# Sums of absolute weights on ScalarE instead of VectorE, and a third pair of gate/up banks

**Profile.** One profiled execution on the slowest core, in us unless ns is written; L12 is line 12 of the kernel. 1 busy time (PEld: TensorE's weight loads), 2 busy tenths in 40 slices (PEclk: granted clock), 3 DMA queues, 4 the chain that ended last, 5 costly groups with the idle time before them and its releaser, 6 DMA issues.

```text
span 10276.3 us, 105510 instructions; the slowest of 8 cores (10211.9 to 10276.3 us)
## 1 busy us (share of the span) xinstructions
PE 5574.4 (54%) x29954; PEld 2935.6 (29%) x29954; DVE 3469.7 (34%) x6817; ACT 2084.9 (20%) x6423; POOL 503.8 (5%) x939
## 2 busy tenths in 40 slices
PE   2221334455555556662163666667667675655757
PEld 1111112233344444442021222223222232222222
DVE  3333444443333333333213333334434333022020
ACT  1211323333333334331000111111111121000000
POOL 0000000000000000000100000000000000111212
PEclk6665555555555555555576888888888888988989
DMA  4334111110100000003633333333333323444444
GB/s 127 113 119 125 44 41 35 36 37 27 32 27 23 28 27 17 24 23 99 153 113 132 100 100 102 97 105 102 101 105 100 105 93 125 128 141 146 121 139 128
DMA packets 367326, 883.62 MB, mean 86 GB/s; under 512 B 44977, under 2 KB 122930, under 8 KB 352306
## 3 DMA queue, kind: packets, MB, share of 16 engines
q1 hardware_dynamic: 194114, 503.50, 15.0%
q0 software_dynamic: 98928, 306.24, 10.8%
q10 hardware_dynamic: 73728, 67.14, 2.1%
HBM read 755.07 MB, written 159.39 MB: 89 GB/s over the span
## 4 chain that ended last, share of the span: by engine, by line
DMA 31%; PE 26%; DVE 20%; issue 13%; DVEq 5%; ACT 3%; SPq 1%; another core or an unknown queue 1%; ACTq 0%; POOL 0%; POOLq 0%
DMA wpre<-wdT 7%; DMA wpre<-wgT 7%; DMA csb<-wdq_s 7%; DMA wpre<-wuT 5%; PE pE L630 4%; DVE pbuf L635 3%; PE pA L531 3%; PE pD L648 3%; PE pC L648 3%; DVE xbuf L893 2%; DVE atb L896 2%; DVE hmaxp L982 2%; DVE wsums L245 2%; PE pA L478 1%; DVE mh L548 1%
## 5 line engine op out<-in xcount | busy, mean ns | idle before, releaser
L893 DVE TENSOR_SCALAR xbuf<-wpre,wsinv 128x512 f32<-128x512 f32 (+1 forms) x640 | 344.4, 538 | 1612.5 <-DMA wpre<-wdT 645.0
L630 PE MATMUL pE<-identb,pbuf 128*128 128x128 bf16 x3200 | 425.2, 306 | 510.6 <-DVE pbuf L613 503.9
L267 PE MATMUL pE<-identb,tb 128*128 128x128 bf16 x896 | 100.5, 281 | 1065.0 <-ACT tb L333 570.5
L531 PE MATMUL pA<-ktdup,tb 64*128 64x128 bf16 x2176 | 355.8, 298 | 536.6 <-ACT pbuf L568 508.4
L970 ACT ACTIVATE xbuf<-xbuf 128x512 f32<-128x512 f32 x256 | 161.2, 630 | 2306.3 <-DVE hmaxp L982 2303.9
L245 DVE TENSOR_REDUCE wsums<-wpre 128x1 f32<-128x1024 f32 x384 | 459.1, 1216 | 384.8 <-DMA wpre<-wgT 197.9
L635 DVE COPY pbuf<-pE 128x1024 bf16<-128x1024 bf16 (+7 forms) x512 | 294.1, 574 | 862.8 <-PE pE L630 799.2
L553 ACT ACTIVATE negb<-mh 128x1 f32<-128x1 f32 x512 | 103.8, 203 | 2308.0 <-DVEq L550 2308.0
L1106 PE MATMUL pA<-csb,ktdup 128*128 128x512 bf16 x1024 | 399.3, 390 | 304.3 <-DMA csb<-wdq_s 223.8
L168 POOL DMA_DIRECT2D csb<-wdq_s x512 | 275.2, 537 | 4895.4 <-DVE hmaxp L982 3440.3
L568 ACT ACTIVATE pbuf<-pA,negb 128x512 bf16<-128x512 f32 (+3 forms) x768 | 487.1, 634 | 62.8 <-PE pA L531 24.6
(11 more groups left out here) (165 smaller groups left out, 9545.4 us busy)
## 6 DMA issues: line engine op xcount, KB each, us to landing
wpre<-wgT POOLq DMA_DIRECT2D x128, 512.0 KB, 4.5
wpre<-wuT POOLq DMA_DIRECT2D x128, 512.0 KB, 4.5
wpre<-wdT POOLq DMA_DIRECT2D x128, 512.0 KB, 4.1
wpre<-wgT SPq DMA_DIRECT2D x256, 256.0 KB, 3.1
wpre<-wuT SPq DMA_DIRECT2D x256, 256.0 KB, 3.2
wpre<-wdT SPq DMA_DIRECT2D x128, 512.0 KB, 4.4
h_s<-f32a SPq DMA_DIRECT2D x256, 256.0 KB, 2.1
csb<-wdq_s POOLq DMA_DIRECT2D x512, 128.0 KB, 2.6
```

The lines of the kernel that those rows point to most:

```text
L531: e.matmul(d2, q2, ktdup[p2 * 64:p2 * 64 + 64, (h2 // 4) * 2048 + jj * 128: (h2 // 4) * 2048 + (jj + 1) * 128], start=True, stop=True),
L630: w.run("T", lambda e, kk=k, g=g0, b2=bank: e.transpose(b2[:, kk * 128:(kk + 1) * 128], pf[:, (g + kk) * 128:(g + kk + 1) * 128], identb[: ...
L893: w.run("V", lambda e, s2=slot, q2=qa, ws=wsel, n3=n2: e.tensor_scalar(q2, s2[:, 0:n3], wsinv[:, ws:ws + 1], MAGIC, ALU.mult, ALU.add))
```

**Old kernel.**

| what | value |
|---|---|
| time, median of 2 runs | 10285.31 us (10262.75 to 10307.86) |
| the profiled execution | 10277.91 us, span 10276.3 us |
| TensorE (PE) busy | 5574.4 us, 54% |
| VectorE (DVE) busy | 3469.7 us, 34% |
| ScalarE (ACT) busy | 2084.9 us, 20% |
| GpSimd (POOL) busy | 503.8 us, 5% |
| stage 1, about | 0 to 1090 us |
| stage 2, about | 1090 to 4740 us |
| rest of the pre-pass, about | 4740 to 5036 us |
| gate/up stage, about | 5480 to 8550 us |

**Reference program.**

```python
def _quant_weight(w):
    scale = jnp.mean(jnp.abs(w)) + EPS
    wq = jnp.clip(jnp.round(w / scale), -1.0, 1.0)
    return (wq, scale)
...
gate = jax.nn.silu(_qlinear(x, w_gate))     # 2048 -> 8192
up = _qlinear(x, w_up)                      # 2048 -> 8192
return _qlinear(gate * up, w_down)          # 8192 -> 2048
...
xn = _layernorm(x, axis=-1)
x = x + attn(xn, wq, wk, wv, wo) + ffn(xn, w_gate, w_up, w_down)
```

**Change tried.** The load of a pre-pass slice is issued by ScalarE instead of GpSimd's queue, and the sum is an activation (Abs, with the sum over the row accumulated) on ScalarE instead of a reduction on VectorE. The order of the calls in the program stays. One drain of VectorE goes. In the gate/up stage the banks pG and pH make a third pair.

```diff
-        pre = {"iss": 0, "done": 0, "ld": [], "absV": [0, 0]}
+        pre = {"iss": 0, "done": 0, "ld": [], "absS": [0, 0]}
...
-                    sn = "dD%d" % (2 + k % 2)
-                    w.wait("G", "sV", pre["absV"][k % 2])
-                    dma("G", slot, src, sn)
+                    sn = "dP%d" % (k % 2)
+                    w.wait("S", sn, c[sn])
+                    w.wait("S", "sS", pre["absS"][k % 2])
+                    w.run("S", lambda e, s=slot, r=src: e.dma_start(s, r),
+                          inc=sn, incn=16)
...
-                w.wait("V", pre["ld"][kd][0], pre["ld"][kd][1])
-                w.run("V", lambda e, s=slot, cc=col: e.reduce_sum(
-                    wsums[:, cc:cc + 1], s, axis=AXX,
-                    apply_absolute_value=True), inc="sV")
-                pre["absV"][kd % 2] = c["sV"]
+                w.wait("S", pre["ld"][kd][0], pre["ld"][kd][1])
+                w.run("S", lambda e, s=slot, cc=col, kp=kd % 2: e.activation(
+                    pjunk[:, kp * 1024:kp * 1024 + 1024], s, AF.Abs,
+                    accum_out=wsums[:, cc:cc + 1]), inc="sS")
+                pre["absS"][kd % 2] = c["sS"]
...
         w.wait("V", "sS", c["sS"])
-        w.run("V", lambda e: e.drain())
...
-        gate_bank = [pA, pC]
-        up_bank = [pB, pD]
+        gate_bank = [pA, pC, pG]
+        up_bank = [pB, pD, pH]
...
-                gb = gate_bank[ti % 2]
-                ub = up_bank[ti % 2]
+                gb = gate_bank[ti % 3]
+                ub = up_bank[ti % 3]
```

More of the change, by code:

```diff
@@ L920, in plan @@
         quant_pump(40, -1)
-        gate_bank = [pA, pC]
-        up_bank = [pB, pD]
+        gate_bank = [pA, pC, pG]
+        up_bank = [pB, pD, pH]
         bfree = {"pA": ("sV", 0), "pB": ("sV", 0), "pC": ("sV", 0),
-                 "pD": ("sV", 0)}
-        bname = {id(pA): "pA", id(pB): "pB", id(pC): "pC", id(pD): "pD"}
+                 "pD": ("sV", 0), "pG": ("sV", 0), "pH": ("sV", 0)}
+        bname = {id(pA): "pA", id(pB): "pB", id(pC): "pC", id(pD): "pD",
+                 id(pG): "pG", id(pH): "pH"}
         hdma = [0, 0]
```

**After the run.** The kernel now needs 4.2% less time.

The changed kernel takes 9849.42 us (median of 9 runs, 9831.03 to 9868.86) against 10270.54 us for the kernel before, timed beside it. The ratio is 0.9584, with a 95% interval of 0.9565 to 0.9602: 4.2% faster. The prediction was 9,895 us, between 9,720 and 10,110.

The account below looks back on a forecast made before the run. It took stage 1 as bound by sums ending VectorE's tile, the gate/up stage by ScalarE's wait for VectorE and VectorE's for loads. 240 + 20 + 60 + 10 + 60 = 390 us off 10,285 us gave 9,895 us, range 9,720 to 10,110.

Parts of the forecast that it names:

- Stage 1 bound by the sums at the end of VectorE's tile, and by ScalarE afterwards: Stage 1: sums run beside the tile, 57.8 us to about 43 us; 240 us gained, plus 20 us at wq's load.
- Stage 2: Stage 2: 160 sums, 195 us, leave VectorE; ScalarE has room but is blocked by pairs; 60 us gained.
- ScalarE's blocking: Stage 2: each pair of sums blocks ScalarE about 5.5 us, its second load being issued only inside the pair.
- The third pair of banks: Gate/up stage: helps only each weight block's last tiles, which quantize nothing; 4 us for each of 16 blocks, 60 us.
- The strongest way to the other side: Stage 2 exponentials delayed 320 us, stage 1 gains only 120 us, banks nothing; kernel ends near 10,485 us.
- The rest of the sums behind stage 2: After stage 2: the remaining sums stay bound by loads; 10 us gained.

**Why the prediction was right, and which terms were off.**

The main cause of the outcome (4.2% faster, 9849 us against 10271 us) is that the sums of absolute weights no longer stand in VectorE's program order at the end of each stage-1 tile. With ScalarE kept from starting them before VectorE's last copy of the tile, and nothing else changed, the kernel took 10046 us: 197 us of the 421 us are the overlap alone. The next largest part, about 100 us, is TensorE's shorter wait at the start of the tiles of stage 2, which I did not foresee.

- **Stage 1 bound by the sums at the end of VectorE's tile, and by ScalarE afterwards: right.** I predicted a tile of 43 us and 260 us for the stage. A tile went from 57.8 us to 43.5 us, and the stage lost 233 us. The other DMA queue did not make this: with the loads back on GpSimd's queue, stage 1 ended at 773.9 us, against 784.4 us in the changed kernel and 1017.8 us before. Nor did the sum itself: on ScalarE but without the overlap, stage 1 ended at 976.9 us, so 192 us of the 233 us are the overlap, and at most 41 us are left for all else.
- **Stage 2: the right way, but the gain came from elsewhere.** I counted 60 us, as VectorE's 195 us of sums less ScalarE's blocking. It was 118 us, and of the term that I had counted, the heads, only about 10 us came: pairs of sums lengthened the heads by 106 us in all on VectorE and by 96 us on ScalarE. What I left out was the start of the tile, where VectorE's last pair of sums delayed the store and the next load, and its new loads, with the load of the rotary table that was queued between them, ran beside that load: TensorE's wait there fell from 189.5 us to 91.0 us. In the kernel before, moving the five pairs to heads inside the tile brought the same wait to 88.1 us (and the kernel from 10274 us to 10244 us, as the pair then cost its time inside a head). ScalarE's blocking is real: ScalarE issues the second load only inside the pair, and waits for it. With the loads on GpSimd, the pairs lengthened the heads by 14 us in all instead of 96 us, and the stretch from the first Q matmul to the end of the sums was another 46 us shorter.
- **A term that I did not have: the load of the output weights, 41 us.** It was queued on GpSimd behind the pre-pass loads, and with those gone it was issued over 500 us before it was needed. With the pre-pass loads back on GpSimd, the scales and the output projection took 434.7 us instead of 396.2 us.
- **The third pair of banks, 60 us: wrong.** I thought that TensorE limits the last tiles of each weight block, which quantize nothing. The kernel before already passed them in 3.25 us each in the block looked at, of which ScalarE waited 1.05 us for VectorE and nothing for TensorE. With two pairs the kernel took 9839.7 us, as fast as with three (9849.4 us). In the changed kernel the rotation began anew in each block, so that its tile 15 and tile 0 of the next block used the same pair (15 waits of TensorE, 400 us); with one rotation over all blocks those waits were gone and the kernel took 9830.9 us, with intervals of the ratios that overlap. In the traces the gate/up stage goes at the pace of VectorE's quantizing and the loads that it waits for, in most tiles 10.6 us before and 10.7 us after, whatever banks TensorE has; no run varied that pace.
- **The strongest way to the other side** was that ScalarE's blocking delays the exponentials by 4 us in each of 80 pairs, 320 us, and the kernel ends near 10,485 us. Over all tiles a pair on ScalarE lengthened a head by 3.5 us at the start of a tile, near the 4 us that I feared, but only by 0.8 us elsewhere: 96 us in all over 64 pairs, the 16 at the tiles' ends aside, where the pairs on VectorE had cost 106 us.

The errors (stage 1 27 us too much, stage 2 58 us too little, the load 41 us missing, the banks 60 us too much) mostly cancelled: 390 us predicted, 421 us measured. That the sum came so close is in part luck; stage 1 is the term that was understood. The rest of the sums behind stage 2 gained 24 us instead of 10 us, and why stays open.

In stage 2 of the changed kernel, at one pair of sums, ScalarE's next head started at 3024.81 us, right behind the pair's last row (3024.72 us plus 0.19 us, which overlap), though the maximum that it needed was done at about 3023.5 us. The Trainium skill's page "PSUM — Partial Sum Buffer", in "Engine vs sequencer instructions", calls the queues of ScalarE, VectorE and GpSimd strictly first in, first out; these rows agree, and so does the load of the output weights on GpSimd, which came out behind the pre-pass loads.

The pre-pass loads landed in 4.5, 4.5 and 4.1 us (median, for the three weights) from GpSimd's queue, and in 5.4, 4.0 and 4.5 us from ScalarE's. With the sums on ScalarE and the loads back on GpSimd, so that the same work ran beside them, it was 5.7, 4.3 and 4.1 us. The Trainium skill's page "DMA: Bandwidth & Descriptors", in "Issuing engine by pattern", has the hardware path of the sync and scalar queues generally faster; for these 512 KB loads the traces do not bear that out: from GpSimd's queue the loads of the first weight went from 4.5 to 5.7 us by what ran beside them, and the change of queue made 0.3 to 0.4 us, in either direction.

**What to carry to other kernels.**

Work that stands in one engine's program order between two tiles can cost its whole time there (21 us of a 57.8 us tile here), and another engine that is idle in that stretch can hide it, up to its own time for the tile (14 us of the 21 us came back); read from the timeline which engine has finished its tile, not from the busy shares. Before moving it, look at what its position alone does: whether its loads meet the tile's first load, and what stands behind it in a DMA queue. An engine that both issues a load and waits for it in program order holds up its next work by that wait. More banks gained nothing here, where the reader waited for VectorE and VectorE for its loads; look for a wait of the reader for the filling engine before adding them.

**What the runs showed that I had not expected.**

- Loads and stores slowed each other by what ran beside them. In stage 1 of the changed kernel, where the sums' loads now run beside the stores of the normed and quantized input, those stores land in 6.3 and 7.9 us (median) instead of 2.7 and 4.2 us, and eight sums take 28 us where they took 20 to 23 us when kept behind the tile; with them kept there, the stores landed in 2.6 and 4.3 us again. In stage 2 the load of the normed input landed in 4.4 us instead of 8.7 us once the pre-pass loads and the load of the rotary table were out of its way.
- Small transfers feel it too: between the store and the reload of the row sums (1.5 KB) 7.6 us passed beside the loads of the output weights (5040.1 to 5047.7 us), and 2.9 us without them (4664.2 to 4667.1 us).
